# Gated cross-attention block with mixture-of-experts layer: ticks ordered by token group, output products of four heads in one run, renewal rolling over the half boundary

## The diff under test

The ticks of an iteration now go pair 0 and pair 1 of group 0, then pair 0 and pair 1 of group 1. The output product is made in every second tick, over both pairs: 12 matmuls run into one bank and one add follows, for each of four tiles. The projections are made one tick ahead, those of tick 3 for the next iteration (two, four, two, four of them), into three banks in turn. Scores, the turned values and the turned probabilities share one bank, and the softmax works in one place. The low part of the attention output is made by VectorE in the next tick, between its shift and its sum. The raw weights and the context share three staging buffers. At the change of half, context, tables and tokens are renewed by pieces of a group during the last iteration's ticks and the next one's first. The opening loads and prepares group 0 first. The expert layer's steps are the same with other buffers.

```diff
-SEQ = ["K0", "K1", "V0", "Q0a", "Q0b", "Q1a", "Q1b", "V1", "Q2a", "Q2b", "Q3a", "Q3b"]
+SEQ = ["Q0a", "Q0b", "K0", "V0", "Q1a", "Q1b", "Q2a", "Q2b", "K1", "V1", "Q3a", "Q3b"]
+BANKS = 3
+def ahead(s):
+    return [["Q1a", "Q1b"], ["Q2a", "Q2b", "K1", "V1"], ["Q3a", "Q3b"], ["Q0a", "Q0b", "K0", "V0"]][s]
...
-        score = sb("score", [P, GB, S])
-        expo = sb("expo", [P, GB, S])
-        prob = sb("prob", [P, GB, S])
+        soft = sb("soft", [P, GB, S])
-        o_hi = sb("o_hi", [P, 2, GROUP], F32R)
-        o_lo = sb("o_lo", [P, 2, GROUP], F32R)
+        o_hi = sb("o_hi", [P, PAIRS, 2, GROUP], F32R)
+        o_lo = sb("o_lo", [P, PAIRS, 2, GROUP], F32R)
-        proj_ps = [bank("proj_ps0"), bank("proj_ps1")]
-        score_ps = bank("score_ps")
-        prob_ps = bank("prob_ps")
+        proj_ps = [bank(f"proj_ps{i}") for i in range(BANKS)]
+        soft_ps = bank("soft_ps")
...
 GpSimd, one iteration (without the boundary's parts)
+                for s in range(TICKS):
+                    if units:
+                        times_sin(units[0], owner)
+                    if s == 1:
+                        wo_part(0, it + 1)
+                    if s == 2 and not ending:
+                        wq_part(0, it + 2)
+                    if s == 3 and not ending:
+                        wq_part(1, it + 2)
+                    for name in units[1:]:
+                        times_sin(name, owner)
+                    if s == 1:
+                        wo_part(1, it + 1)
+                    if s == 2 and not ending:
+                        wkv_part(it + 2)
...
 VectorE, one tick (without the boundary's parts)
+                    nc.vector.tensor_tensor(soft_v, soft_ps[:, :], bias, ALU.add).then_inc(masked_done, 1)
+                    nc.vector.reduce_max(row_max[:, :], soft[:, :, :], AX_X).then_inc(max_done, 1)
+                    nc.vector.tensor_tensor(soft[:, :, :], soft[:, :, :], per_row(row_max[:, :], S),
+                                            ALU.subtract).then_inc(shift_done, 1)
+                    if s > 0:
+                        outputs_lo(it, s - 1)
+                    elif not start:
+                        outputs_lo(it - 1, TICKS - 1)
+                    nc.vector.reduce_sum(row_sum[:, :], soft[:, :, :], AX_X).then_inc(sum_done, 1)
+                    nc.vector.reciprocal(row_inv[:, :], row_sum[:, :]).then_inc(inv_done, 1)
+                    nc.vector.tensor_tensor(soft[:, :, :], soft[:, :, :], per_row(row_inv[:, :], S),
+                                            ALU.mult).then_inc(probs_done, 1)
+                    if not last:
+                        times_cos(units[0], owner)
+                        add_rotated(units[0], owner)
+                    if pair == 0 and not (start and s == 0):
+                        keep_values(it, g)
+                    if outputs:
+                        add_output(done_half, done_it, done_g, 0)
+                    if not last:
+                        times_cos(units[1], owner)
+                    if outputs:
+                        add_output(done_half, done_it, done_g, 1)
+                    if not last:
+                        add_rotated(units[1], owner)
+                    if pair == 1 and not last:
+                        times_cos(units[2], owner)
+                        add_rotated(units[2], owner)
+                    if outputs:
+                        add_output(done_half, done_it, done_g, 2)
+                        add_output(done_half, done_it, done_g, 3)
...
 TensorE
+            def project_output(it, g, t, opening=False):
+                m = it * GROUPS + g
+                if not (opening and t < 2):
+                    pe.wait_ge(y_added, m * GT + t - 1)
+                tok = slice(t * P, (t + 1) * P)
-                        three_products(y_ps[t % 2][:, :], [
-                            (o_hi[:, h, tok], o_lo[:, h, tok], wo_hi[:, pair, h, :], wo_lo[:, pair, h, :])
-                            for h in range(2)]).then_inc(y_done, 1)
+                three_products(y_ps[t % 2][:, :], [
+                    (o_hi[:, pair, h, tok], o_lo[:, pair, h, tok], wo_hi[:, pair, h, :], wo_lo[:, pair, h, :])
+                    for pair in range(PAIRS) for h in range(2)]).then_inc(y_done, 1)
...
+                for s in range(TICKS):
+                    rotated = [3, 5, 8, 10][s]
+                    outputs = pair == 0 and not (start and s == 0)
+                    pe.wait_ge(rope_done, it * ROT + rotated)
+                    pe.wait_ge(probs_copied, n)
+                    ...                                   # scores of 8 sequences, 2 heads, into soft_ps
+                    make(units[0], s)
+                    if pair == 0 and not (start and s == 0):
+                        turn_values(it, g)
+                    make(units[1], s)
+                    if outputs:
+                        project_output(done_it, done_g, 0, opening=start and done_g == 0)
+                        project_output(done_it, done_g, 1, opening=start and done_g == 0)
+                    if pair == 1 and not last:
+                        make(units[2], s)
+                    pe.wait_ge(probs_done, n + 1)
+                    ...                                   # four transposes of soft into soft_ps
+                    if outputs:
+                        project_output(done_it, done_g, 2)
+                        project_output(done_it, done_g, 3)
+                    if pair == 1:
+                        make(units[3], s)
+                    pe.wait_ge(probs_copied, n + 1)
+                    pe.wait_ge(o_lo_ready, n * 2)
+                    ...                                   # attention of 4 tiles into attn_ps
```

More of the change, by code:

```diff
@@ L59, with place, before @@
 FFN_GROUPS = FFN_TILES // GT
[L60 to L89, removed]
+def ahead(s):
+    return [["Q1a", "Q1b"], ["Q2a", "Q2b", "K1", "V1"], ["Q3a", "Q3b"], ["Q0a", "Q0b", "K0", "V0"]][s]
+def place(name, opening=False):
+    order = OPENING if opening else SEQ
+    u = order.index(name)
+    rotated = [n for n in order if n[0] != "V"]
+    return u, rotated.index(name) if name[0] != "V" else None, int(name[1]) // 2 if name[0] == "Q" else int(name[1])
+def before(u, back, opening):
+    order = OPENING if opening else SEQ
+    return (order[u - back], 0) if u >= back else (SEQ[u - back + PROJ], 1)
 def flamingo_block(nc, x, ctx_t, mask, pos, gains, wq, wo, wkv, a_t, b_t, router_t, keys_t, rope, ident, out):
@@ L301, in flamingo_block, with tokens_of, x_cols, boundary @@
+        def tokens_of(j, t):
+            return resid[:, (j % FFN_GROUPS) * GT + t, :]
+        def x_cols(j, t):
+            return slice((j % 2) * GROUP + t * P, (j % 2) * GROUP + (t + 1) * P)
+        def boundary(half, first, closing):
+            return half if first else half + 1 if closing else None
         block = stack.enter_context(nc.Block())
[L303 to L308, removed]
@@ L338, in _, with load_piece @@
[L338 to L345, removed]
+            def load_piece(h, j):
+                chunks, cols = piece_cols(j)
+                if h < HALVES:
+                    src = ctx_t.rearrange("(c p) t -> p c t", p=P)[:, chunks, h * HT + cols.start:h * HT + cols.stop]
+                else:
+                    src = (a_t if j < 2 else b_t)[:, chunks, :]
+                sp.dma_start(two_chunks(piece_raw[h][j]), src).then_inc(piece_landed[j], 16)
@@ new lines, in iteration @@
+            def iteration(it, h=None):
+                ending = h == HALVES
+                for s in range(TICKS):
+                    units = [n for n in ahead(s) if n[0] != "V"] if not (ending and s == 3) else []
+                    owner = it + 1 if s == 3 else it
+                    if units:
[4 more added lines that the diff above has]
+                        wq_part(0, it + 2)
+                    if s == 2 and ending:
+                        router_part()
+                    if s == 3 and not ending:
[3 more added lines that the diff above has]
+                    if s == 1:
+                        wo_part(1, it + 1)
@@ L498, in _ @@
             pool.wait_ge(pos_step, POS_STEPS)
-            gather(0)
+            gather(0, 0)
+            pool.wait_ge(wkv_lo_ready, 1)
+            gather(0, 1)
+            pool.wait_ge(trig_ready, 2)
+            times_sin("K0", 0, opening=True)
+            inverse_root(0)
+            wq_part(0, 1)
+            times_sin("Q0a", 0, opening=True)
+            inverse_root(1)
+            wq_part(1, 1)
+            times_sin("Q0b", 0, opening=True)
+            pool.wait_ge(trig_ready, 4)
             for half in range(HALVES):
-                iteration(half, half * KVH, first=True)
+                if half == 1:
+                    pool.wait_ge(trig_ready, 8)
+                iteration(half * KVH)
@@ new lines, in staging_free, with swap @@
+            def staging_free(u, it, opening):
+                name, back = before(u, 2, opening)
```

(267 more changed lines are left out.)

1240 lines of the change are left out of this document (455 added, 785 removed).

## What the kernel has to compute

```python
def attention(x, ctx, pos, mask, Wq, Wk, Wv, Wo):      # H=32 query heads, KVH=8, D=128
    q = rope((x @ Wq).reshape(nb, 64, 32, 128), pos)
    k = rope((ctx @ Wk).reshape(nb, 64, 8, 128), pos)
    v = (ctx @ Wv).reshape(nb, 64, 8, 128)             # each k, v head serves 4 query heads
    scores = where(mask == 0, -1e9, q @ k.T / sqrt(128))
    return softmax(scores) @ v @ Wo

def experts(x, A, B, Wr, keys):                        # 64 experts of rank 8, 16 chosen
    gate = softmax_over_top_16((x @ Wr.T) @ keys.T)
    return ((x @ A.T) * gate_per_expert) @ B.T * 2

x = x + tanh(g_xattn) * attention(layernorm(x), ctx_4096, ...)
x = x + tanh(g_ffn) * experts(layernorm(x), ...)
```

## Baseline

| what | before |
|---|---|
| median of three runs | 1330.36 us (1328.16 to 1331.51) |
| profiled execution, its own time | 1330.01 us |
| its span | 1328.2 us |
| TensorE busy | 1236.1 us (93%) |
| VectorE busy | 952.1 us (72%) |
| ScalarE busy | 479.1 us (36%) |
| GpSimd busy | 465.0 us (35%) |
| adds of outputs to the residual (L836) | 256 of 742 ns, 186.3 us |
| TensorE busy in 0 to 20, 20 to 40, 40 to 60 us | 8.58, 10.68, 15.79 us |
| TensorE busy in 300 to 400 us | 96.26 us |
| TensorE busy in 600 to 620 us | 10.22 us |
| TensorE busy in 1150 to 1200 us | 41.73 us |

### One profiled run, no edit

How to read it: one execution, slowest core, us unless ns; L and a number is a source line. 1 busy time by engine, 2 the same in 40 slices (tenths; PEclk the granted TensorE clock), 3 DMA queues, 4 the chain that set the end, 5 groups by cost and what they waited for, 6 DMA issues and landing times.

```text
span 1328.2 us, 22507 instructions
## 1 busy us (share of the span) xinstructions
PE 1236.1 (93%) x7984; PEld 996.6 (75%) x7984; DVE 952.1 (72%) x1430; ACT 479.1 (36%) x765; POOL 465.0 (35%) x271
## 2 busy tenths in 40 slices
PE   4799999999999999996999999999999999979998
PEld 4677777777777777775777777777777777768886
DVE  5686767676767778687776768676767676887664
ACT  4333333434334333443434343333433434332110
POOL 4334332433434243445424333433342433540000
PEclk9899999999999999998999999999999999989999
DMA  9101010010101000112101010101010010100101
GB/s 331 68 33 48 33 35 30 32 47 32 47 32 47 32 32 32 48 49 95 49 33 42 23 47 32 47 32 47 16 47 32 32 47 8 64 0 9 40 32 48
DMA packets 18044, 60.71 MB, mean 46 GB/s; under 512 B 2512, under 2 KB 2640, under 8 KB 17616
## 3 DMA queue, kind: packets, MB, share of 16 engines
q1 hardware_dynamic: 16768, 57.43, 12.3%
q0 software_dynamic: 768, 2.10, 0.5%
q10 hardware_dynamic: 464, 0.60, 0.1%
HBM read 55.92 MB, written 4.19 MB: 45 GB/s over the span
## 4 chain that ended last, share of the span: by engine, by line
issue 39%; PE 28%; POOL 18%; DVE 9%; ACT 2%; POOLq 0%; DVEq 0%; ACTq 0%
POOL swapped L445 11%; PE proj_ps L1171 5%; PE proj_ps L1173 5%; PE proj_ps L1172 5%; PE y_ps L1171 3%; POOL wq_lo L399 3%; DVE q_rot L818 3%; PE y_ps L1173 2%; PE y_ps L1172 2%; POOL wo_lo L399 2%; POOL wkv_lo L399 2%; PE score_ps L1317 2%; ACT swapped L585 1%; PE attn_ps L1354 1%; DVE o_lo L980 1%
## 5 line engine op out<-in xcount | busy, mean ns | idle before, releaser
L445 POOL TENSOR_TENSOR swapped<-swapped,sin_t 128x512 f32<-128x512 f32 x160 | 224.3, 1402 | 519.2 <-ACT swapped L585 518.3
L1171 PE MATMUL y_ps<-wo_hi,o_hi 128*128 128x512 f32 x512 | 207.1, 405 | 38.7 <-DVE o_lo L980 19.8
L818 DVE TENSOR_TENSOR q_rot<-straight,swapped 128x512 f32<-128x512 f32 x128 | 186.8, 1459 | 53.8 <-DVE straight L803 31.7
L1171 PE MATMUL proj_ps<-x_hi,wq_hi 128*128 128x512 f32 x512 | 208.4, 407 | 4.6 <-DVE x_lo L768 4.6
L836 DVE SCALAR_TENSOR_TENSOR resid<-y_ps,gate_gain,resid 128x512 f32<-128x512 f32 x256 | 186.3, 742 | 25.0 <-PE y_ps L1173 24.7
L1173 PE MATMUL proj_ps<-x_hi,wq_lo 128*128 128x512 f32 x512 | 201.3, 393 | 0.0
L1172 PE MATMUL proj_ps<-x_lo,wq_hi 128*128 128x512 f32 x512 | 200.7, 392 | 0.0
L1173 PE MATMUL y_ps<-wo_hi,o_lo 128*128 128x512 f32 x512 | 200.6, 392 | 0.0
L1172 PE MATMUL y_ps<-wo_lo,o_hi 128*128 128x512 f32 x512 | 200.3, 391 | 0.0
L980 DVE TENSOR_TENSOR o_lo<-attn_ps,o_hi 128x512 fp32r<-128x512 f32 x128 | 82.4, 686 | 111.9 <-ACT o_hi L670 111.6
L584 ACT COPY swapped<-proj_ps 64x512 f32<-64x512 f32 x160 | 93.3, 583 | 171.8 <-PE proj_ps L1173 170.8
(11 more groups left out here) (156 smaller groups left out, 1939.7 us busy)
## 6 DMA issues: line engine op xcount, KB each, us to landing
wq_raw<-wq_dram SPq DMA_DIRECT2D x32, 512.0 KB, 3.2
wo_raw<-wo_dram SPq DMA_DIRECT2D x32, 512.0 KB, 3.2
wkv_raw<-wkv_dram SPq DMA_DIRECT2D x15, 512.0 KB, 3.2
out_dram<-q_rot SPq DMA_DIRECT2D x16, 256.0 KB, 2.0
wo_raw<-ctx_t_dram SPq DMA_DIRECT2D x4, 512.0 KB, 5.4
resid<-x_dram SPq DMA_DIRECT2D x4, 512.0 KB, 12.3
resid<-x_dram SPq DMA_DIRECT2D x1, 2048.0 KB, 18.5
wq_raw<-ctx_t_dram SPq DMA_DIRECT2D x3, 512.0 KB, 3.6
```

Source lines behind the costliest of these rows:

```text
L445: nc.gpsimd.tensor_tensor(swapped[:, u % 2, :], swapped[:, u % 2, :], sin_t[:, grp * GROUP:(grp + 1) * GROUP], ALU.mult).then_inc(sin_done, 1)
L818: nc.vector.tensor_tensor(dst, straight[:, r % 2, :].rearrange("p (b q) -> p b q", q=S), swapped[:, u % 2, :].rearrange("p (b q) -> p b q" ...
L1171: nc.tensor.matmul(ps, l_hi, r_hi, start=begin and i == 0, stop=False)
```

## On the chip

Run time went up by 0.9%.

| | before | after |
|---|---|---|
| median | 1330.09 us (4 runs, 1328.16 to 1331.51) | 1342.04 us (4 runs, 1341.3 to 1342.36) |
| span of the profiled execution | 1328.2 us | 1339.5 us |
| TensorE busy | 1236.1 us | 1242.4 us |
| TensorE idle (span less busy) | 92.1 us | 97.1 us |
| mean granted clock of TensorE | 0.986 | 0.967 |

The ratio is 1.009, 95% interval 1.0073 to 1.0108: slower by 0.9%. The forecast was 1291 us, faster by 3%. TensorE has the same 7984 matmuls in both; it is idle 5.0 us longer and busy 6.3 us longer.

The account below looks back on a forecast made before the run. The prediction took TensorE to bound the kernel where the change acts: 1330 us, less about 50 us of waits won, plus 11 us for the late key, gave 1291 us, between 1268 and 1322 us.

Parts of the forecast that it names:

- TensorE bounds, only its idle time can be won: Steady part: TensorE is busy 96.26 of 100 us with an unchanged matmul count, so only its 92 us idle can be won.
- The two waits that recur in every iteration go, about 36 us: TensorE's waits for attention output's low part (19.8 us) and for output banks (18.9 us) go or nearly go, winning 36 us.
- Renewal by pieces takes the 9.6 us at the change of half: At the change of half, rolling renewal should take TensorE's 9.6 us wait for the first normalised tile.
- The opening gains 5 us: The opening needs half the context and tokens before its first work, against 11.2 us of waiting for context: 5 us won.
- The rotated key is late by 0.7 us in tick 1, 11 us in all: Tick 1's key projection is third of four, so the next scores wait an estimated 0.7 us, for 16 iterations: 11 us lost.
- 4.1 us of work against 4.2 us of cover: Tick 1: swap, GpSimd's product and VectorE's add, 4.1 us, hidden only by a projection (2.7 us), transposes and attention (about 1.5 us).
- The strongest rival of the forecast: Softmax's one bank and buffer make ticks serial: 1.5 us waits in 64 ticks, 96 us, giving 1376 us; slower overall: 0.10.

## Review

### Why the prediction was wrong

The main cause: in the tick that rotates a group's key, two weight operations of GpSimd, 2.4 us each, stretch VectorE's adds from 0.69 to 2.8 us. TensorE then waits 2.29 us for the key in 14 of 16 iterations, and its clock drops behind 11 of these waits, for 1.5 us more each. With these two operations alone moved behind the key's add, the changed kernel took 1299.4 us instead of 1342.0, against 1330 before.

Point by point:

- *TensorE bounds, only its idle time can be won.* The first half is right, the second is not. With the same 7984 matmuls idle time rose by 5.0 us and busy time by 6.3 us, as the mean granted clock fell from 0.986 to 0.967. And with the order of three pieces of work mended (see below) TensorE was busy for 1222.7 us, 13.4 us less than before, at a clock of 0.984; why is open.
- *The two waits that recur in every iteration go, about 36 us.* Right in the steady part: per iteration they were 1.15 us for the low part of the attention output, 0.76 and 0.37 us for an output bank, and none is left. Of 38.7 us in all, 8.6 us came back as one wait at the passage to the experts, where VectorE had statistics and gates ahead of the last low part, so 30.1 us were won. Moving that low part ahead of the statistics won 5.2 us.
- *Renewal by pieces takes the 9.6 us at the change of half.* Wrong. That wait is gone, but TensorE waits there 5.5, 3.5, 1.5 and 0.8 us in other places. The iteration of the change and the next one took 160.4 us together before and 160.3 us after. Normalising earlier on VectorE won 8.1 us over all such places.
- *The opening gains 5 us.* Missed. TensorE still waits 10.3 us for its first context, 10.6 before, and in the first 60 us it is idle for 24.2 us, 25.0 us before, at a lower granted clock (0.66 and 0.74 from 20 to 60 us, 0.78 and 0.88 before).
- *The rotated key is late by 0.7 us in tick 1, 11 us in all.* This is the step that failed. The place was right and the size was not: 2.29 us for that key, 0.39 us for the other, 37.0 us in all; waits for rotated keys and queries together rose from 9.0 to 39.0 us, and the clock took 1.5 us more 11 times. That is about 46 us where the forecast had 11. The removal of this collision was worth 42.6 us, more than the whole forecast gain of 39 us. The forecast was off by 51 us in all: some 35 us lie in this step, and the gains of the three points above that did not come cover the rest.

The error of size lies in how a mean was read, and in a term without a sum. The forecast put VectorE's add at 1.5 us, the mean of 128, and GpSimd's sine product at 1.4 us. With the swap this came to 4.1 us of work against 4.2 us of cover, so that its 0.7 us of lateness was an allowance and not the difference of the two. In the changed kernel 5.9 us pass from the start of the key's swap to the end of its add, and 3.3 us once the two weight operations are behind the add. Hardly an add takes the mean: in the kernel before about three in five take 0.7 us and the others 1.7 to 3.2 us. VectorE's timeline has one of each kind:

```profile
303.36 0.69 DVE L818 TENSOR_TENSOR q_rot<-straight,swapped 128x512 f32<-128x512 f32 x1 [0.64 <-DVE straight L803]
...
333.05 2.81 DVE L818 TENSOR_TENSOR q_rot<-straight,swapped 128x512 f32<-128x512 f32 x1 [0.74 <-POOL swapped L445]
```

And what GpSimd ran beside the second:

```profile
332.92 2.40 POOL L399 TENSOR_TENSOR wq_lo<-wq_raw,wq_hi 128x1024 fp32r<-128x1024 f32 x1
```

The long kind was there before, where a low part stood beside a query whose rotation had slack. The change put low parts beside the last rotation before the scores. Two runs separate the ways in which they hurt; in the changed kernel the first low part stands ahead of the last two sine products and the second behind them. With both low parts behind the key's sine product but still beside its add, the scores waited 1.27 us, the clock stayed up, and the kernel took 1312.6 us. With both behind the add, the scores of that tick did not wait, and it took 1299.4 us.

The strongest rival of the forecast, that one bank and one buffer make each tick a serial chain, did not come about. TensorE of the changed kernel waits nowhere for probabilities; the chain bit through the rotated key, at two ticks of four (2.29 and 0.39 us), not through 1.5 us in each.

What the design holds once these orders are mended: with the weights' low parts behind the key's add, the last attention output's low part ahead of the statistics and the tiles normalised ahead of the softmax's sum, the kernel took 1280.2 us, below the forecast, and a steady iteration 67.4 to 67.5 us against 70.7 to 70.8 before.

Not tried: earlier loads of the table rows at the change of half, for which TensorE waits 8.6 us there in the kernel with all three moves. Nor was the effect of the clock isolated from the wait that precedes it; the 1.5 us are read from iterations with and without the fall.

### What to carry to other kernels

When work moves between ticks, list for the operation that ends the critical hand-over what the other engines run beside it, and ask whether that can wait until the hand-over is done. A mean duration far above the shortest of its shape can be a sign of two kinds, as here; look at both in the timeline, and take the long one for the sum where the neighbour that makes it long is scheduled. Idle time won in one place counts only if the clock and the next hand-over let it through: the change took 30.1 us from TensorE's waits for the attention's low part and the output banks, and added 30.0 us to its waits for rotated keys and queries.

### What the runs showed of the hardware

VectorE operations that read two tiles in SBUF were held while GpSimd ran a tensor operation: the rotation's add 0.69 to 2.8 us, the softmax's shift 0.69 to 2.00 us, its last product 0.69 to 1.72 us. Beside the low parts of GpSimd, the mask's add, which reads PSUM and SBUF, and the row maximum, which reads one tile, kept their 0.69 us. The Trainium skill, page "SBUF — State Buffer", section "SBUF: two separate sides", says that VectorE and GpSimd share a pair of ports held as an exclusive lock for a whole instruction, by a VectorE operation with two SBUF inputs among others, where GpSimd's operation reads SBUF. The traces agree: the key's add ended 0.55 us and the shift 0.54 us after the low part beside them, near the 0.69 us that each takes alone, as if it had done its work only then.

A TensorE wait of 2.29 us was followed 11 times of 14 by a stretch at 1.2 GHz (wide matmuls 0.43 us apart instead of 0.23), one of 1.27 us at the same place never in 14. A wait can thus cost more than its length: where the clock fell, it cost 1.5 us beside the 2.29.
